# A hand-written schedule over five engines: every item of a pipelined state-space layer moved to another slot

## The chip, the cores and the metric

The kernel runs on one core of one Trainium2 chip. The metric is device time in microseconds (us) of one launch, the median of several runs.

## The reference

There are 64 images with 128 text tokens each. Everything below is float32.

```python
h = conv16x16(x) + conv_b                        # (64, 196, 192): 14 x 14 patches, 768 values each
h = h + pos_table[pos_ids]
h = concat([h, rosa(x_txt)], axis=1)             # 128 embedding rows chosen by longest suffix match: 324 tokens
a = layernorm(h)
xz = a @ W_in ; xp, z = silu(xz[:, :384]), xz[:, 384:]
x_dbl = xp @ W_x                                 # 48 columns for dt, 16 for B, 16 for C
dt = softplus(x_dbl[:48] @ W_dt + b_dt)
for t in tokens: s = exp(dt*A)*s + (dt*xp)*B ; ys[t] = sum_n(s*C)      # 384 channels x 16 states
y = (ys + D_skip*xp) * silu(z)
m = layernorm(a + y @ W_out) * gamma + beta
h = h + m
out = h + gelu(layernorm(h) @ W0 + b0) @ W1 + b1 # 192 -> 768 -> 192
```

## The kernel before, in words

**Steps.** The batches go through a pipeline of steps (`Step`, `run`). A step scans one batch `b`. In the same step, the batch `f = b + 2` gets its front (embedding, first layernorm, first half of `W_in`), the batch `a = b + 1` gets what is ahead of its scan (second half of `W_in`, B and C, dt), and `c = b - 1` gets what is behind it (output projection, two layernorms, feed-forward). Two steps stand in a hardware loop.

**Slots.** A step has 16 slots, `for j in range(UNITS)`, and each engine's program is written out by slot, in its own order. The state update is cut into 16 units of 128 partitions x 972 columns (32 channels x 4 states by 3 blocks x 324 tokens). In its slot j each engine first does its part of the scan and then whatever `if j == ...` puts there:

- ScalarE: `decay(b, j + 2)`, three exponentials into one of two PSUM buffers `states`. It waits until `weigh(b, j)` has read that buffer (`prod_done`).
- GpSimd: `drive(b, j + 3)`, the product of `u_rep` and B into one of four `dBx` buffers.
- VectorE: `scan(b, j)`, which needs decay and drive j, and `weigh(b, j)`, the product with C into one of four `prod` buffers.
- TensorE: `sums(b, j - 1)`, three matrix products of `prod` with `fold` that add the 4 states of a partition group into `y_ps`. It waits for `weigh(b, j - 1)`. A new third of the channels begins with a product with `d_diag` (the D_skip term), in units 0, 4 and 8.

`gate(b, k)` on VectorE multiplies a third of the channels in `y_ps` with silu(z), once `sums` has done units 0 to 7, 0 to 11 or 0 to 15.

**Items and work banks.** All other matrix products are items that go through two PSUM banks (`work`, `WORK = 2`). `ORDER` lists the items in the order in which TensorE fills them, and the place in this list says which bank an item has. `begin` makes TensorE wait until the item two places before has been drained. The items are: P0, the patch embedding (24 records in the trace), drained by `embed` on VectorE; T0 and T1, transposes of `xn`, and M0 to M2, first half of `W_in` (`project`), drained by ScalarE (`turned`, `gates`); Z0 to Z2, second half of `W_in`, drained by `gates`; X1 and X0, the products for dt and for B and C; D0 to D2, the product with `W_dt`, drained by Abs and Relu on ScalarE; O0 and O1, the output projection (`to_tokens`, 18 records), drained by `mixed` on VectorE; U0 and U1, transposes, and F0 to F5, the wide layer, drained by `turned` and `hidden`; G0 and G1, the narrow layer (36 records), drained by `output` on VectorE.

**Where the items stand before (slot of TensorE / slot of the drain).** O 0/1, Z 0/1, X 3/3, D 4/4, U 8/8, F 9 and 10/9 and 10, P0 11/12, G 12 and 13/14, T 14/14, M 15/15. Silu over all of `xz` stands in ScalarE's slot 2, the softplus in its slots 4 to 6 (Ln with its two table loads in 6), Gelu with its two table loads in slot 11. `normalise` stands in slots 3 (first norm behind the scan), 7 (second) and 13 (front). GpSimd has `norm` in slots 2, 6 and 13, the softplus repair (`corr`, `dt`) and `u` in slots 7 and 8, and the text rows in slots 3, 4 and 10.

**The DMA queue.** SyncE (SP) issues in one order: save B and C and load them spread over the partitions (`bcr`), save `dt` to DRAM and load it spread (`dt_rep`, four chunks), the same for `u` (`u_rep`), the next image, the outputs, the last chunks. GpSimd issues the two indirect loads of the text.

Of the kernel before, what the change touches and what calls it, by code (L numbers as in the profile page):

```python
# [11 lines left out]
P = 128  # L12
# [12 lines left out]

FRONT = {"P": 1, "T": 2, "M": 3}
AHEAD = {"Z": 3, "X": 2, "D": 3}
# [47 lines left out]
class Step:  # L75


    def __init__(self, batch, first, front=True, ahead=True, scan=True, behind=True):
        self.batch, self.front, self.ahead, self.scan, self.behind = batch, front, ahead, scan, behind
        kinds = (FRONT if front else {}) | (AHEAD if ahead else {}) | (BEHIND if behind else {})  # L80
        self.items = {x: first + i for i, x in enumerate(x for x in ORDER if x[0] in kinds)}
        self.first, self.end = first, first + len(self.items)
# [14 lines left out]
def build(nc, img_d, txt_d, convw_d, convb_d, pos_d, posid_d, emb_d, win_d, wx_d, wdt_d, bdt_d, alog_d, dskip_d,  # L97
# [24 lines left out]
    with ExitStack() as ctx:  # L122
# [28 lines left out]
        b1 = sb("b1", [P, C])  # L151
        row_table = sb("row_table", [P, NB], I32)
# [55 lines left out]
        posted = sem("posted")  # L208
# [7 lines left out]
        silu_done = sem("silu_done")  # L216
        gelu_done = sem("gelu_done")
# [22 lines left out]
        h2b_done = sem("h2b_done")  # L240
# [11 lines left out]
        EMBED = Step(Batch(-2), 0, ahead=False, scan=False, behind=False)  # L252
        PRE = Step(Batch(-1), EMBED.end, scan=False, behind=False)
        FIRST = Step(Batch(0), PRE.end, behind=False)

        def odd(it):
            return Step(Batch(1, it), FIRST.end)

        def even(it):
            return Step(Batch(2, it), odd(it).end)  # L260

        LOOPS = NB // 2 - 2
        REST = Step(Batch(NB - 3), FIRST.end + LOOPS * 2 * len(ORDER))
        NEXT = Step(Batch(NB - 2), REST.end, front=False)
        LAST = Step(Batch(NB - 1), NEXT.end, front=False, ahead=False)
        POST = Step(Batch(NB), LAST.end, front=False, ahead=False, scan=False)
        assert FIRST.end % WORK == 0

        def run(eng, step):
            step(EMBED)  # L270
            step(PRE)
            step(FIRST)
            with eng.Fori(0, LOOPS) as it:
                step(odd(it))
                step(even(it))
            step(REST)
            step(NEXT)
            step(LAST)
            step(POST)

# [50 lines left out]
        def _(sp):  # L331
# [45 lines left out]
            def step(s, load=True):  # L377
                f, a, b, c = s.batch.plus(2), s.batch.plus(1), s.batch, s.batch.plus(-1)
# [11 lines left out]


# [22 lines left out]
                if s.front and load:  # L414
                    bank, uses = s.work("P0")
                    wait_sp(filled[bank], uses + 1)
                    sp.dma_start(img[:, f.par, 0:KT * NPATCH], img_d[f.plus(2).index()].rearrange("p k t -> p (k t)"))\
                      .then_inc(img_in[f.par], 16)
                if s.behind:
                    for g in range(2):  # L420
                        bank, uses = s.work(f"G{g}")
                        wait_sp(drained[bank], uses + 1)
                    sp.dma_start(out_d[c.index(), 0:NPATCH, :].rearrange("(t p) c -> p t c", p=TP),
                                 obuf[0:TP, c.par, 0:2, :]).then_inc(out_stored[c.par], 16)
                    sp.dma_start(out_d[c.index(), NPATCH:NTOK, :], obuf[:, c.par, 2, :])\
                      .then_inc(out_stored[c.par], 16)
                if s.ahead:
# [7 lines left out]
            step(FIRST)  # L435
            with sp.Fori(0, LOOPS - 1) as it:
                step(odd(it))
                step(even(it))
            first = FIRST.end + (LOOPS - 1) * 2 * len(ORDER)
            step(Step(Batch(NB - 5), first))  # L440
            step(Step(Batch(NB - 4), first + len(ORDER)), load=False)
            step(REST, load=False)
            step(NEXT)
            step(LAST)
            step(POST)
            for q in range(2):
                sp.wait_ge(out_stored[q], 32 * (NB // 2) + 1)

        @block.gpsimd
        def _(pool):  # L450
# [26 lines left out]
            link(nc.gpsimd.memset(ones, 1.0))  # L477
            link(nc.gpsimd.memset(far, FAR))
# [41 lines left out]
            def step(s):  # L520
                f, a, b, c = s.batch.plus(2), s.batch.plus(1), s.batch, s.batch.plus(-1)
                for j in range(UNITS):
# [6 lines left out]
                    if j == 2 and s.behind:  # L529
                        norm(c, 1)  # L530
                    if j == 3 and s.front:
# [9 lines left out]
                    if j == 4 and s.front:  # L541
# [3 lines left out]
                                                bounds_check=V - 1, oob_is_err=False).then_inc(emb_in, 16)  # L545
                    if j == 4 and s.behind:
# [4 lines left out]
                        nc.gpsimd.tensor_tensor(res[:], xn2[:], h_post[:, c.par], ALU.add).then_inc(h2_done, 1)  # L551
                    if j == 6 and s.behind:
                        norm(c, 2)
                        nc.gpsimd.tensor_tensor(h_post[:, c.par], res[:], b1[:, None, :].broadcast_to([P, 3, C]),
                                                ALU.add).then_inc(h2b_done, 1)
# [13 lines left out]
                    if j == 9 and s.scan:  # L569

                        wait_drained(pool, s, 7)
# [493 lines left out]
```

## Time and profile before

| | |
|---|---|
| median of 3 runs | 4982.06 us (4980.31 to 4985.32) |
| profiled execution | 4982.27 us, span 4980.5 us |
| mean granted TensorE clock | 0.836 of full |
| TensorE products busy | 3674.4 us, 74% |
| VectorE busy | 3833.6 us, 77% |
| ScalarE busy | 3331.6 us, 67% |
| GpSimd busy | 3750.2 us, 75% |

The names in the profile are PE for TensorE, PEld for its weight loads, DVE for VectorE, ACT for ScalarE, POOL for GpSimd and SPq for the DMA queue of SyncE. A row names the line of the kernel, the tile written and the tiles read. A float32 product shows as two records. L937 is `scan`, L947 `weigh`, L954 `gate`, L963 `embed`, L971 the sums of `mixed` and `output`, L606 `decay`, L613 `normalise`, L622 `gates`, L697 Gelu, L741 and L740 `sums`, L754 `project`, L817 P0, L773 `to_tokens`, L516 `drive`. "idle before <-releaser" is how long the engine had stood still and what ended it.

### The profile page before, as it was taken

The numbers are of one execution on the slowest core, as the hardware profiler recorded it, in microseconds if no ns is written. First come the engines' busy times: TensorE is split into PE (matmuls) and PEld (weight loads), VectorE is DVE, ScalarE is ACT, GpSimd is POOL, SyncE is SP. The second block draws the span as 40 slices with busy tenths as digits, with TensorE's granted clock in tenths as the row PEclk, the third lists the DMA queues.
The fourth block names the chain that finished last, engine by engine and source line by source line (L and its number), as shares of the span: only waits on it lengthen the run. The fifth ranks groups of instructions, "written<-read, shape, count | busy, mean of one in ns | idle before, by whom it ended". The sixth has DMA issues, their size and how long they took to land.

```text
span 4980.5 us, 64070 instructions
## 1 busy us (share of the span) xinstructions
PE 3674.4 (74%) x16549; PEld 2041.0 (41%) x16549; DVE 3833.6 (77%) x3768; ACT 3331.6 (67%) x5957; POOL 3750.2 (75%) x2785
## 2 busy tenths in 40 slices
PE   3577777777777777777777777777777777777776
PEld 2243443443443443443443443443443443443433
DVE  5677877778778778777778777778777778778775
ACT  1567667667667677676677677677677677676673
POOL 3778778778777787787787787787787787787774
PEclk9788888888888888888888888888888888888887
DMA  2332232232232232332332332332332332322320
GB/s 55 112 105 85 99 105 84 97 107 83 95 112 77 97 115 74 100 115 72 101 112 74 103 107 77 105 106 79 105 105 79 105 102 82 105 93 91 100 86 25
DMA packets 194639, 464.60 MB, mean 93 GB/s; under 512 B 30357, under 2 KB 103892, under 8 KB 194608
## 3 DMA queue, kind: packets, MB, share of 16 engines
q1 hardware_dynamic: 189008, 463.57, 28.3%
q0 software_dynamic: 5600, 0.67, 0.1%
q8 instruction: 13, 0.21, 0.0%
q14 instruction: 18, 0.15, 0.0%
HBM read 388.14 MB, written 82.18 MB: 94 GB/s over the span
## 4 chain that ended last, share of the span: by engine, by line
PE 38%; ACT 22%; DVE 20%; issue 14%; POOL 3%; DMA 1%; DVEq 1%; SPq 0%; ACTq 0%; POOLq 0%
PE work L754 19%; DVE states L937 10%; ACT states L606 9%; PE y_ps L741 6%; PE work L817 5%; DVE big L947 4%; PE work L793 3%; ACT xn L613 3%; DVE stats L927 2%; PE y_ps L740 2%; PE work L762 2%; ACT L651 2%; ACT L684 2%; ACT L680 2%; ACT corr L679 1%
## 5 line engine op out<-in xcount | busy, mean ns | idle before, releaser
L516 POOL TENSOR_TENSOR big<-big,bcr 128x972 f32<-128x972 f32 x1024 | 2303.7, 2255 | 759.3 <-DVE states L937 574.0
L937 DVE TENSOR_TENSOR_SCAN states<-states,big 128x972 f32<-128x972 f32 x1024 | 2233.9, 2182 | 256.8 <-ACT states L606 256.8
L606 ACT ACTIVATE states<-big,A 128x324 f32<-128x324 f32 x3072 | 1471.0, 521 | 851.0 <-DVE big L947 849.4
L741 PE MATMUL y_ps<-big,fold 128*32 128x324 f32 x6144 | 1031.9, 527 | 326.1 <-DVE big L947 326.1
L947 DVE TENSOR_TENSOR big<-states,bcr 128x972 f32<-128x972 f32 x1024 | 1191.4, 1163 | 71.1 <-DVE states L937 7.3
L754 PE MATMUL work<-xT,w_in 96*128 96x324 f32 x1536 | 654.1, 586 | 213.5 <-ACT xz L622 132.3
L754 PEld LDWEIGHTS work<-xT,w_in 96*128 96x128 f32 x1536 | 376.6, 257 | 495.2 <-ACT xz L622 164.7
L741 PEld LDWEIGHTS y_ps<-big,fold 128*32 128x32 f32 x6144 | 222.1, 119 | 850.9 <-DVE big L947 481.5
L954 DVE TENSOR_TENSOR yz<-y_ps,xz 128x324 f32<-128x324 f32 x192 | 94.0, 490 | 549.7 <-PE y_ps L741 549.7
L762 PE MATMUL work<-ident,xn 98*96 98x98 f32 (+1 forms) x768 | 134.7, 330 | 454.0 <-ACT xn L613 454.0
L754 PE MATMUL work<-x2T,w 96*128 96x324 f32 x1536 | 459.4, 449 | 0.6 <-ACT x2T L641 0.6
L628 ACT ACTIVATE gT<-work,b 128x324 f32<-128x324 f32 x384 | 203.6, 530 | 334.7 <-PE work L754 328.2
L773 PE MATMUL work<-w,gT 128*128 128x192 f32 x2304 | 415.0, 335 | 11.5 <-ACT gT L697 11.5
L773 PEld LDWEIGHTS work<-w,gT 128*128 128x128 f32 x2304 | 377.6, 192 | 78.3 <-ACT gT L697 45.2
L754 PEld LDWEIGHTS work<-x2T,w 96*128 96x128 f32 x1536 | 287.1, 194 | 197.5 <-issue 91.5
L622 ACT ACTIVATE xz<-work 128x324 f32<-128x324 f32 x384 | 160.4, 434 | 267.9 <-PE work L754 267.8
L762 PEld LDWEIGHTS work<-ident,xn 98*96 98x96 f32 (+1 forms) x768 | 95.3, 162 | 547.1 <-issue 322.3
L817 PE MATMUL work<-convw,img 128*128 128x192 f32 x1536 | 272.4, 335 | 6.1 <-issue 6.0
L817 PEld LDWEIGHTS work<-convw,img 128*128 128x128 f32 x1536 | 253.6, 193 | 39.8 <-issue 39.8
L793 PE MATMUL work<-xz,w_dt_rows 128*48 128x324 f32 x384 | 166.6, 587 | 108.2 <-ACT xz L654 108.2
L773 PE MATMUL work<-w_out,yz 128*128 128x192 f32 x1152 | 207.9, 336 | 44.7 <-DVE yz L954 44.7
L927 DVE BATCH_NORM_STATS2 stats<-res 128x6 f32<-128x192 f32 x384 | 112.6, 349 | 152.6 <-POOL res L551 146.0
(123 smaller groups left out, 4336.2 us busy)
## 6 DMA issues: line engine op xcount, KB each, us to landing
big<-dt_blocks SPq DMA_DIRECT2D x256, 486.0 KB, 5.2
big<-u_blocks SPq DMA_DIRECT2D x256, 486.0 KB, 4.4
bcr<-bc_rows SPq DMA_DIRECT2D x128, 648.0 KB, 4.9
img<-img_dram SPq DMA_DIRECT2D x64, 588.0 KB, 7.1
u_blocks<-u SPq DMA_DIRECT2D x256, 121.5 KB, 3.8
dt_blocks<-dt SPq DMA_DIRECT2D x256, 121.1 KB, 2.4
out_dram<-obuf SPq DMA_DIRECT2D x64, 147.0 KB
out_dram<-obuf SPq DMA_DIRECT2D x64, 96.0 KB
```

What stands on the lines that cost most here:

```text
L516: nc.gpsimd.tensor_tensor(rows3(dBx[:, r, :]), rows3(u_rep[:, chunk, :]), bcr[:, b.par, 0, q, None, :].broadcast_to([P, ROWS, NTOK]), ALU. ...
L606: last = nc.scalar.activation(states[:, buf, t], dt_rep[:, chunk, t], ACT.Exp, scale=A[:, e, q:q + 1])
L628: nc.scalar.activation(gT[:, m, :], bank[:, 0:NTOK], ACT.Identity, bias=b0[:, m:m + 1])\
L741: last = nc.tensor.matmul(y[BLOCK * i:BLOCK * i + BLOCK, :], fold[:], prod[:, j % PRODS, r * NTOK:(r + 1) * NTOK], start=False, stop=(q == ...
L754: last = nc.tensor.matmul(bank[:, 0:NTOK], weights[:, k, n0:n0 + P], x[:, k, :], start=(k == 0), stop=(k == 1))
L762: last = nc.tensor.transpose(bank[0:CH, t0:t0 + n], x[0:n, t, k * CH:(k + 1) * CH], ident[0:n, 0:n])
L773: last = nc.tensor.matmul(bank[:, i * C:(i + 1) * C], x[:, k, t0:t0 + P], weights[:, k, :], start=(k == 0), stop=(k == n - 1))
L793: last = nc.tensor.matmul(bank[0:n, 0:NTOK], rows_of[:, k, :], xz[:, a.par, k, :], start=(k == 0), stop=(k == KD - 1))
L817: last = nc.tensor.matmul(bank[:, t * C:(t + 1) * C], img[:, f.par, t0:t0 + P], convw[:, k, :], start=(k == 0), stop=(k == KT - 1))
L927: nc.vector.bn_stats(stats[:, which, t, :], x[:, t, :]).then_inc(stat_done[which], 1)
L937: nc.vector.tensor_tensor_scan(states[:, buf, 0:UNIT], states[:, buf, 0:UNIT], dBx[:, j % DRIVES, :], 0.0, ALU.mult, ALU.add).then_inc(sca ...
L947: nc.vector.tensor_tensor(rows3(prod[:, r, :]), rows3(states[:, buf, 0:UNIT]), bcr[:, b.par, 1, q, None, :].broadcast_to([P, ROWS, NTOK]), ...
```

## The change

Every item gets another slot. The table gives TensorE's slot / the drain's slot.

| item | before | after |
|---|---|---|
| X | 3/3 | 0/0 |
| O | 0/1 | 1/2 |
| D | 4/4 | 3/4 |
| P0 | 11/12 | 4/6 |
| Z | 0/1 | 7/7 |
| U, F | 8 to 10 | 8 to 10 |
| T | 14/14 | 11/11 |
| M | 15/15 | 12/12 |
| G | 12, 13/14 | 13/slot 0 of the next step |

Silu was one operation over all of `xz` of one batch, in slot 2. Now one pair of table loads in slot 14 serves two batches: the M half of `f` (`silu_done`) and the Z half of `a` (`gate_done`), in two operations. The gates on VectorE stand ahead of the scans 1, 9 and 13, where they stood behind the scans 0, 8 and 12. The last sum (`output`) and the output stores stand in slot 0 of the next step (`out`, a new last step `OUT`), and read `res` instead of `h_post`. The bias `b1` was added to `h_post` by GpSimd; now TensorE adds it to G with a product of a row of ones and `b1`. GpSimd's text rows start in slot 0, its `norm` calls are in slots 3, 6 and 7, and `h_post` and `x_post` are made in slots 2 and 5 with a semaphore each. The loop holds steps 2 and 3, and two steps stand ahead of it that are written out.

```diff
-ORDER = (["O0", "O1", "Z0", "Z1", "Z2", "X1", "X0", "D0", "D1", "D2", "U0", "U1"] + [f"F{m}" for m in range(6)]
-         + ["P0", "G0", "G1", "T0", "T1", "M0", "M1", "M2"])
+ORDER = (["X1", "X0", "O0", "O1", "D0", "D1", "D2", "P0", "Z0", "Z1", "Z2", "U0", "U1"] + [f"F{m}" for m in range(6)]
+         + ["T0", "T1", "M0", "M1", "M2", "G0", "G1"])
...
 # SyncE
+                if s.out:
+                    for item in (2, 1):
+                        bank, uses = s.work(item)
+                        wait_sp(drained[bank], uses + 1)
+                    sp.dma_start(out_d[e.index(), 0:NPATCH, :]...).then_inc(out_stored[e.par], 16)
+                    sp.dma_start(out_d[e.index(), NPATCH:NTOK, :], obuf[:, e.par, 2, :])...
                 if s.ahead:
...
+                if s.front and load:
+                    ... img load, waits for P0 filled
+                if s.ahead:
                     for chunk in range(CHUNKS):
                         wait_sp(dt_in[chunk], b.count(16, 16))
...
 # GpSimd
+                    if j == 2 and s.scan:
+                        wait_alone(pool, xn_done, b.count(3, 3))
+                        nc.gpsimd.tensor_tensor(h_post[:, b.par], h[:, b.par], beta..., ALU.add).then_inc(h_posted, 1)
+                    if j == 3 and s.behind:
+                        norm(c, 1)
...
+                    if j == 5 and s.scan:
+                        nc.gpsimd.tensor_copy(x_post[:], xn[:, b.par]).then_inc(x_posted, 1)
                     if j == 6 and s.behind:
                         norm(c, 2)
-                        nc.gpsimd.tensor_tensor(h_post[:, c.par], res[:], b1..., ALU.add).then_inc(h2b_done, 1)
+                    if j == 7 and s.front:
+                        norm(f, 0)
...
 # ScalarE
-                    if j == 1 and s.ahead:
-                        if s.behind:
-                            act.wait_ge(y_read, c.count(KD, KD))
-                        gates(a, "Z", KD)
-                    if j == 2 and s.ahead:
-                        nc.scalar.preload_act_table_set("silu_and_others")
-                        ...
-                        nc.scalar.activation(xz[:, a.par], xz[:, a.par], ACT.Silu).then_inc(silu_done, 1)
-                        nc.scalar.preload_act_table_set("exp_and_others")
...
                     if j == 7 and s.behind:
                         normalise(c, 2, res, xn2, xn2_done)
+                    if j == 7 and s.ahead:
+                        if s.behind:
+                            act.wait_ge(y_read, c.count(KD, KD))
+                        gates(a, "Z", KD)
                     if j == 8 and s.behind:
                         turned("U", x2T)
+                    if j == 8 and s.front:
+                        wait(act, x_posted, s.batch.count(1, 1))
+                        normalise(f, 0, h[:, f.par], xn[:, f.par], xn_done)
...
+                    if j == 12 and s.front:
                         if s.scan:
-                            act.wait_ge(fold_done, s.batch.count(UNITS, 3 * QUADS))
+                            act.wait_ge(fold_done, s.batch.count(UNITS, 2 * QUADS + 1))
                         gates(f, "M", 0)
+                    if j == 14 and (s.front or s.ahead):
+                        nc.scalar.preload_act_table_set("silu_and_others")
+                        ...
+                            nc.scalar.activation(xz[:, f.par, 0:KD], xz[:, f.par, 0:KD], ACT.Silu).then_inc(silu_done, 1)
+                            nc.scalar.activation(xz[:, a.par, KD:2 * KD], ..., ACT.Silu).then_inc(gate_done, 1)
+                        nc.scalar.preload_act_table_set("exp_and_others")
...
 # TensorE, to_tokens
+                        if bias is not None:
+                            nc.tensor.matmul(bank[:, i * C:(i + 1) * C], ones_row[:], bias, start=True, stop=False)
...
+                    if j == 7 and s.ahead:
+                        project("Z", range(3), w_in, xT, KD)
...
+                    if j == 13 and s.behind:
+                        pe.wait_ge(gelu_done, c.count(1, 1))
+                        to_tokens("G", gT, w1, KH, 0, b1[0:1, :])
+                        to_tokens("G", gT, w1, KH, 1, b1[0:1, :])
...
 # VectorE
                 for j in range(UNITS):
+                    if j == 1 and s.behind:
+                        gate(c, 2)
+                    if j == 9 and s.scan:
+                        gate(s.batch, 0)
+                    if j == 13 and s.scan:
+                        gate(s.batch, 1)
                     if s.scan:
                         scan(s.batch, j)
+                    if j == 0 and s.out:
+                        output()
+                    if j == 2 and s.behind:
                         mixed()
                     if j == 5 and s.behind:
                         second()
+                    if j == 6 and s.front:
                         embed()
```

## Rows read from the trace of the kernel before

**Rows 1.** The page's busy line: busy us, share of the span, instructions.

```profile
PE 3674.4 (74%) x16549; PEld 2041.0 (41%) x16549; DVE 3833.6 (77%) x3768; ACT 3331.6 (67%) x5957; POOL 3750.2 (75%) x2785
```

**Rows 2.** Waits of VectorE (DVE): us in total, times, longest us.

```profile
DVE yz L954 <- PE y_ps L741: 549.7, 127, 5.9
...
DVE states L937 <- ACT states L606: 256.8, 193, 18.7
...
DVE stats L927 <- POOL res L551: 146.0, 64, 6.3
```

**Rows 3.** Timeline, VectorE: scan(b, 0) of the second batch and of the sixty-third.

```profile
208.65 2.18 DVE L937 TENSOR_TENSOR_SCAN states<-states,big 128x972 f32<-128x972 f32 x1
...
4792.81 2.18 DVE L937 TENSOR_TENSOR_SCAN states<-states,big 128x972 f32<-128x972 f32 x1
```

**Rows 4.** Timeline, VectorE, one step: start us, us, what, idle before.

```profile
2450.73 0.49 DVE L954 TENSOR_TENSOR yz<-y_ps,xz 128x324 f32<-128x324 f32 x1 [5.53 <-PE y_ps L741]
2451.15 0.55 DVE L963 TENSOR_TENSOR h<-work,pos 128x384 f32<-128x384 f32 x1
...
2452.94 1.14 DVE L947 TENSOR_TENSOR big<-states,bcr 128x972 f32<-128x972 f32 x1
2454.00 2.18 DVE L937 TENSOR_TENSOR_SCAN states<-states,big 128x972 f32<-128x972 f32 x1
...
2457.37 2.18 DVE L937 TENSOR_TENSOR_SCAN states<-states,big 128x972 f32<-128x972 f32 x1
```

**Rows 5.** Timeline, ScalarE (ACT), the same step.

```profile
2417.44 0.51 ACT L668 ACTIVATE th<-work,b_dt 128x324 f32<-128x324 f32 x1
2417.85 0.51 ACT L670 ACTIVATE relu<-work,b_dt 128x324 f32<-128x324 f32 x1
...
2423.42 1.42 ACT L606 ACTIVATE states<-big,A 128x324 f32<-128x324 f32 x3
2424.78 1.00 ACT L679 ACTIVATE corr<-th 128x972 f32<-128x972 f32 x1
...
2429.42 1.44 ACT L606 ACTIVATE states<-big,A 128x324 f32<-128x324 f32 x3
2430.80 1.41 ACT L613 ACTIVATE xn<-res,shift,rstd 128x192 f32<-128x192 f32 x3
...
2447.14 1.28 ACT L694 ACT_TABLE_LOAD   x1
2448.44 1.82 ACT L697 ACTIVATE gT<-gT 128x1944 f32<-128x1944 f32 x1
```

**Rows 6.** Timeline, TensorE (PE), one step, the first batch, and a late step.

```profile
2404.12 1.36 PE L754 MATMUL work<-xT,w_in 96*128 96x324 f32 x4 [2.10 <-ACT xz L622]
...
2437.40 3.68 PE L754 MATMUL work<-x2T,w 96*128 96x324 f32 x12
...
2445.83 4.17 PE L817 MATMUL work<-convw,img 128*128 128x192 f32 x24
...
187.96 1.30 PE L741 MATMUL y_ps<-big,fold 128*32 128x324 f32 x6 [2.07 <-DVE big L947]
189.19 5.42 PE L817 MATMUL work<-convw,img 128*128 128x192 f32 x24
...
4731.67 2.53 PE L754 MATMUL work<-xT,w_in 96*128 96x324 f32 x4 [2.03 <-ACT xz L622]
```

**Rows 7.** Timeline, GpSimd (POOL), the same step.

```profile
2414.67 1.39 POOL L548 TENSOR_TENSOR xn<-xn,gamma 128x576 f32<-128x576 f32 x1 [2.07 <-ACT xn L613]
...
2436.64 2.24 POOL L568 TENSOR_TENSOR u<-xz,dt 128x972 f32<-128x972 f32 x1 [0.17 <-POOL dt L565]
...
2452.85 2.29 POOL L516 TENSOR_TENSOR big<-big,bcr 128x972 f32<-128x972 f32 x1 [2.84 <-DMA big<-u_blocks]
```

**Rows 8.** Windows around the transposes U; the figure behind the busy times is PEclk.

```profile
2430.00:2432.00 2.00, 0.00 (x0) 0.00 (x0) 1.40 (x2) 2.00 (x5) 2.00 (x1) 0.50 0.00 0
...
2438.00:2440.00 2.00, 2.00 (x9) 1.42 (x8) 1.90 (x2) 0.53 (x1) 2.00 (x2) 1.00 0.89 195
```

More of the change, by code:

```diff
@@ L75, with __init__ @@
 class Step:
-    def __init__(self, batch, first, front=True, ahead=True, scan=True, behind=True):
+    def __init__(self, batch, first, front=True, ahead=True, scan=True, behind=True, out=True):
         self.batch, self.front, self.ahead, self.scan, self.behind = batch, front, ahead, scan, behind
+        self.out = out
         kinds = (FRONT if front else {}) | (AHEAD if ahead else {}) | (BEHIND if behind else {})
@@ L435, in _ @@
             step(FIRST)
+            step(SECOND)
             with sp.Fori(0, LOOPS - 1) as it:
+                step(even(it))
                 step(odd(it))
[L438 to L442, printed above, removed]
+            first = SECOND.end + (LOOPS - 1) * 2 * len(ORDER)
+            step(Step(Batch(NB - 4), first), load=False)
+            step(Step(Batch(NB - 3), first + len(ORDER)), load=False)
             step(NEXT)
@@ L528, in step @@
                         drive(a, n - UNITS)
[L529 to L531 removed]
+                    if j == 0 and s.front:
                         wait_alone(pool, txt_copied, f.count(1, 0))
@@ L663, in step @@
                         nc.scalar.activation(bc[:], bank[0:2 * NS, 0:NTOK], ACT.Copy).then_inc(drains(s, "X0"), 1)
+                    if j == 3 and s.behind:
+                        normalise(c, 1, res, xn2, mixed_done)
                     if j == 4 and s.ahead:
@@ L764, in turn, with to_tokens @@
                         last.then_inc(full, 1)
-                def to_tokens(item, x, weights, n, g):
+                def to_tokens(item, x, weights, n, g, bias=None):
                     tiles = ((0, 1), (2,))[g]
@@ L771, in to_tokens @@
                         t0 = TOK[t][0]
+                        if bias is not None:
+                            nc.tensor.matmul(bank[:, i * C:(i + 1) * C], ones_row[:], bias, start=True, stop=False)
                         for k in range(n):
-                            last = nc.tensor.matmul(bank[:, i * C:(i + 1) * C], x[:, k, t0:t0 + P],
-                                                    weights[:, k, :], start=(k == 0), stop=(k == n - 1))
+                            last = nc.tensor.matmul(bank[:, i * C:(i + 1) * C], x[:, k, t0:t0 + P], weights[:, k, :],
+                                                    start=(k == 0 and bias is None), stop=(k == n - 1))
                     last.then_inc(full, 1)
@@ L801, in step @@
                                              start=True, stop=True).then_inc(full, 1)
+                    if j == 4 and s.front:
+                        pe.wait_ge(img_in[f.par], f.plus(2).pair_count(16))
+                        bank, full = begin(s, "P0")
+                        for t in range(2):
+                            for k in range(KT):
+                                t0 = k * NPATCH + t * TP
+                                last = nc.tensor.matmul(bank[:, t * C:(t + 1) * C], img[:, f.par, t0:t0 + P],
+                                                        convw[:, k, :], start=(k == 0), stop=(k == KT - 1))
+                        last.then_inc(full, 1)
+                    if j == 7 and s.ahead:
+                        project("Z", range(3), w_in, xT, KD)
                     if j == 8 and s.behind:
@@ L1000, in step @@
                         second()
-                    if j == 8 and s.scan:
-                        gate(s.batch, 0)
-                    if j == 12 and s.scan:
-                        gate(s.batch, 1)
-                    if j == 12 and s.front:
+                    if j == 6 and s.front:
                         embed()
-                    if j == 14 and s.behind:
-                        output()
                     if s.scan:
```

157 lines of the change are left out of this document (65 added, 92 removed).

## The prediction

> **What bounds the kernel now.** I read the page's busy line first [rows 1]: no engine is above 77% of the span, so the question is not which engine is fullest but who waits. The groups of waits answer that [rows 2]: VectorE waits 549.7 us in `gate` for TensorE's sums, 256.8 us in `scan` for ScalarE's decays and 146.0 us in `second` for GpSimd. That is 952.5 us, 14.9 us for each of 64 batches. The two step starts of [rows 3] are 61 steps apart: (4792.81 - 208.65) / 61 = 75.15 us a step. So VectorE has about 60.3 us of work in a step and 14.9 us of waits. The timeline of VectorE [rows 4] prices a slot: 3.37 us from scan to scan, of which 1.06 from the start of `weigh` to the next scan. Sixteen slots are 53.9 us; `mixed`, `second`, `embed`, `output` and the gates are the rest.
>
> The reader is to see one pattern. ScalarE's other work of slot j stands behind `decay(b, j+2)`, which waits for `weigh(j)`. TensorE's work of slot j starts one slot earlier, when `weigh(j-1)` is done. There are two work banks, so the third item of a group of three (D2, Z2, F2, M2) waits until ScalarE has drained the first. TensorE then stands idle in the middle of its slot, and the sums of the next slot stand behind that item. The trace shows this idle ahead of Z2: 2.10 us [rows 6]. Today nothing waits for the sums behind Z2, but `gate(b, 1)` waits 5.53 us for sums that stand behind F and P0 [rows 4].
>
> **What the change costs by itself.** VectorE keeps every instruction. A gate ahead of a scan costs its whole 0.42 us (start of yz to start of h, [rows 4]); between scan and weigh part of it is hidden in the scan's 2.2 us. That is 0 to 0.6 us a step; I take 0.1, so 60.4 us of work. GpSimd loses one addition, and was not the bound. ScalarE's one Silu of 1.8 us becomes two halves of about 1.0 (the 972-wide operation in [rows 5] takes 1.00); it keeps six table loads of 1.28. TensorE gains three bias products, six records of 192 columns at 4.17 / 24 = 0.174 us [rows 6]: 1.0 us a step. Loads of dt and u: from the product `u` on GpSimd to the first drive fed by its rows take 2452.85 - 2436.64 = 16.2 us [rows 7]. In the walk below that product starts some 11.5 us after weigh(6), so its rows are usable at 28, and the next batch's first scan comes at 40: hidden, with 9 us to spare after the drive. The image load goes ahead of dt's saves on the SP queue, but P0 is filled before weigh(6) and dt is done 11 us after it, so it delays nothing. The output stores go to the next step, ahead of the saves of B and C; `output` is in slot 0, before X0 is drained, so these wait for nothing new.
>
> **The walk of one step, wait by wait.** w4 is the end of weigh(4), and so on; durations are from [rows 4] to [rows 6]. TensorE's clock: granted 0.50 of full (1.2 GHz) after the idle ahead of the transposes, and 1.00 again some 5 us after they began [rows 8].
> (a) Slot 6, `embed` waits for P0. D2 stands in TensorE's slot 3, ahead of sums(3) and P0, and needs D0 drained, which is ScalarE's slot 4: w4 + 1.36 (decay) + 0.85 (Abs and Relu) + 0.05. TensorE has then idled some 7 us. D2 1.0, sums(3) 1.25 (1.30 a group at the low clock), P0 5.2 (5.42 right behind one low-clock sum, 4.17 at the full clock): filled at w4 + 9.7. VectorE's scan(6) ends at w4 + 3.4 + 1.3 (`second` with its wait; `embed`'s moments take 1.24 too, start of h to start of big, less 0.55) + 2.2 = w4 + 6.9. Wait 2.8 us. Bounds: all at the full clock 0.5; P0 wholly at the low one (0.35 a record) 6.
> (b) Slot 9, `gate(b, 0)` waits for sums(7), which now stand behind Z2. ScalarE's burst with Ln takes 6.0 from the start of decay(8) to that of decay(9) (2423.42 to 2429.42, [rows 5]); then decay 1.38, `normalise` 1.31, the copy of Z0 0.4: w6 + 9.1. Z2 at the low clock 2.4 (its four records took 2.53 once, 1.36 at the full clock), sums(7) 1.25: w6 + 12.8. VectorE is there at w6 + 6.7. Wait 6.1 us; both at the full clock 4.5. Today slot 9 loses only 0.6, to a decay. This is the largest term: the Z copies stand right behind ScalarE's latest point of the step.
> (c) Slot 14 waits for its decay. The gate lets scan(9) start at w6 + 13.2. The transposes U, sums(8), F0 and F1 (1.2 an item, [rows 6]) follow to 18.5; F2 waits for F0's copy behind decay(11); with sums(9) and (10) F5 is copied at 24.5. Then decay(13) 1.4, T's copies 0.7, Gelu with its loads 4.4, decay(14) 1.4: w6 + 32.5, against a VectorE ready at 30.5. Wait 2.0.
> (d) Slot 15. M2 waits for M0's copy behind that decay and runs at the low clock; decay(15) ends at w6 + 37.0 against 35.9. Wait 1.1; the step ends at w6 + 40.4.
> (e) Slots 0 and 1. M2 ends at w6 + 35.2; sums(12) 1.25, G with bias 7.8 (42 records, three of them slow), three more sums 2.05: w6 + 46.3, 5.9 us into the new step. `output` waits for G1, `gate(c, 2)` for sums(15): 2.1 us together, instead of some 3.4 for `gate(c, 2)` now.
> (f) Slot 2, `mixed` waits for O. scan(1) starts at 6.35 into the step, scan(2) one slot later, and ends at 11.9. X (twelve records at 0.31), sums(0) with its diagonal product 1.35, O's 18 records 3.15, follow the sums at 5.9 and end at 14.0; the first of `mixed`'s two sums needs O0 alone and hides some: 1.8 us.
> (g) Slot 5, `second`: after `normalise` GpSimd's two operations of 1.39 [rows 7]: 0.3 us, instead of 2.3.
> `gate(b, 1)` has its sums ahead of M now: nothing, instead of 5.5. The sum of waits is 2.8 + 6.1 + 2.0 + 1.1 + 2.1 + 1.8 + 0.3 = 16.2. A step: 60.4 + 16.2 = 76.6, against 75.15, so +1.5 us, 61 times: +90. Outside those 61 steps (396 us today) the first batch loses some 3 us to (a) and (b), the last two gain 10, as P0 and the wait for G are gone, and the tail gets 1 of bias: -6. At the start X no longer waits for Z, but `norm(f, 0)` on GpSimd stands ahead of the softplus repair; I take these as even. The profiled execution took 4982.27 us (span 4980.5, 1.8 around it) and lies on the median of the runs, 4982.06. 4982.27 + 90 - 6 = 5066; I say 5065.
>
> At (b) a page bears on Z2. The row has 2.53 us for its four records at the low clock, with the first weights already loaded. The Trainium skill, "TensorE: Matmul & The Clock Gate", sections "Step-by-step: what each phase is for" and "Wait — 56ns, not 53.3ns?", has weights load under running matmuls and a slow matmul spaced by its columns over 1.2 GHz. An estimate by that page is 4 x 324 / 1.2 = 1.1 us for Z2, and the total would be some 80 us lower, close to no change. The row decides, as it is the same product.
>
> **The rivals.** A change of 0.2% is about what a measurement of this kernel can tell from none.
> *The clock stays up* (other side). With the full clock throughout (a) falls to 0.5, (b) to 4.5, (d) to 0.1 and (e) to 1.0: waits of 10.2, a step of 70.6, 61 x -4.5 - 6 = -281, about 4700. For it: TensorE ran a Z2 at the full clock after 2.10 us of idle. Against it: another Z2 after 2.03 us was slow [rows 6], and the idles in (a) and (b) are 6 to 7 us. It decides as soon as it takes 1.5 us off the waits. Chance 0.10 in full, 0.07 for enough of it to end faster.
> *Sums pass a waiting Z2.* If sums(7) ran while Z2 waits for its bank, (b) would be only the decay's 0.5: a step of 71.0, about 4725. Against it: in the steps I read, the sums behind Z2 start only once Z2 has run. Chance 0.04. The same page, in "Step-by-step: what each phase is for", has matmuls in program order and only weight loads pulled ahead; by that rule this rival does not exist.
> *The low clock for longer.* P0 and G wholly slow: +3.2 in (a), +3 in (e), a step near 82, about 5400; half of that gives 5230. For it: an idle in each of TensorE's slots 3, 7 and 12. Against: it came back after some 5 us of work. Chance 0.15.
> *The walk errs elsewhere*: a wait hides another, or Z2 costs its full-clock 1.36 (-1.1 a step, 5000). Even 0.05, faster 0.05.
> *The forecast*, waits of 15.2 to 18: 0.54, own range 5000 to 5180.
>
> **How the numbers follow.** Slower 0.54 + 0.15 = 0.69, same 0.05, faster 0.10 + 0.07 + 0.04 + 0.05 = 0.26. The range leaves out the full-clock end and the wholly slow end: 4840 to 5230.
>
> **What would show it.** In the profile after: one large wait of `gate` a step, some 6 us in slot 9, and none at `gate(b, 1)`; `embed` waits some 3 us for P0 in each step; the wait of `second` almost gone; a mean granted clock at or under today's. The forecast is wrong if ScalarE drains Z0 before weigh(8) ends, if P0 runs at the full clock, or if VectorE's waits for ScalarE are larger than (c) and (d) together.

## The result, and the profile after

The changed kernel takes 5384.18 us (median of 4 runs, 5383.68 to 5385.40), the kernel before 4983.63 (4 runs): a ratio of 1.0805, interval 1.0786 to 1.0824. It is slower by 401 us, where the forecast had +83 and a range that ended at 5230. The sign was right, the size was not.

The busy line of the page of the changed kernel answers to [rows 1]; the second line is the chain of work that ended last, by engine.

```profile
PE 3981.6 (74%) x16933; PEld 2292.1 (43%) x16933; DVE 3871.3 (72%) x3768; ACT 3350.0 (62%) x6023; POOL 3669.8 (68%) x2722
...
PE 58%; ACT 18%; DVE 13%; issue 10%; POOL 0%; ACTq 0%; DMA 0%; DVEq 0%; SPq 0%; POOLq 0%
```

VectorE, ScalarE and GpSimd do what they did. TensorE is busy for 307 us more, although only 384 records were added, and more than half of the chain that sets the end is TensorE's. The mean granted clock says why: 0.792, against 0.836 before. With two levels, 0.50 and 1.00, that is 42% of the span at the low one (2239 of 5382 us) instead of 33% (1634 of 4981).

VectorE's waits after, for [rows 2]: us in total, times, longest us.

```profile
DVE yz L967 <- PE y_ps L752: 425.1, 126, 6.4
DVE h L976 <- PE work L819: 310.4, 64, 26.0
DVE obuf L985 <- PE work L786: 279.5, 125, 28.5
DVE states L949 <- ACT states L612: 220.6, 125, 2.4
...
DVE stats L939 <- POOL res L567: 35.8, 64, 6.3
```

The wait for GpSimd in `second` fell from 146.0 to 35.8 us, and that of `gate` from 549.7 to 425.1. In exchange `embed` waits 310.4 us for P0 (40.3 before) and `output` 279.5 us for G (33.3 before).

VectorE's timeline of one step, for [rows 4]; a step now runs from the scan at 2403.26 to the one at 2485.19.

```profile
2403.26 2.19 DVE L949 TENSOR_TENSOR_SCAN states<-states,big 128x972 f32<-128x972 f32 x1 [2.28 <-ACT states L612]
...
2408.01 2.19 DVE L949 TENSOR_TENSOR_SCAN states<-states,big 128x972 f32<-128x972 f32 x1 [1.28 <-ACT states L612]
...
2415.54 0.56 DVE L985 TENSOR_TENSOR obuf<-work,res 128x384 f32<-128x384 f32 x1 [1.97 <-PE work L786]
2418.21 0.36 DVE L985 TENSOR_TENSOR obuf<-work,res 128x192 f32<-128x192 f32 x1 [2.11 <-PE work L786]
...
2427.06 0.56 DVE L985 TENSOR_TENSOR res<-work,x_post 128x384 f32<-128x384 f32 x1 [1.10 <-PE work L786]
...
2440.19 0.88 DVE L939 BATCH_NORM_STATS2 stats<-res 128x6 f32<-128x192 f32 x3 [0.48 <-POOL res L567]
...
2449.12 0.56 DVE L976 TENSOR_TENSOR h<-work,pos 128x384 f32<-128x384 f32 x1 [4.48 <-PE work L819]
...
2465.17 0.50 DVE L967 TENSOR_TENSOR yz<-y_ps,xz 128x324 f32<-128x324 f32 x1 [6.36 <-PE y_ps L752]
...
2485.19 2.19 DVE L949 TENSOR_TENSOR_SCAN states<-states,big 128x972 f32<-128x972 f32 x1 [2.26 <-ACT states L612]
```

The figure in brackets is the idle time ahead of the instruction. This step takes 81.93 us, the mean over 61 steps is 81.78; before it was 75.15. So +6.6 us, 61 times, is +404 of the 401.9 us by which the span grew.

TensorE's timeline of the same step, for [rows 6]: M2 and G, D2 and P0, then Z2, each with what stands behind it.

```profile
2403.64 2.53 PE L765 MATMUL work<-xT,w_in 96*128 96x324 f32 x4 [3.80 <-ACT xz L628]
2406.10 1.30 PE L752 MATMUL y_ps<-big,fold 128*32 128x324 f32 x6
2407.33 1.00 PE L784 MATMUL work<-b,ones_row 1*128 1x192 f32 x2
2408.26 4.21 PE L786 MATMUL work<-w,gT 128*128 128x192 f32 x12
2412.40 0.96 PE L784 MATMUL work<-b,ones_row 1*128 1x192 f32 x2
2413.29 2.22 PE L786 MATMUL work<-w,gT 128*128 128x192 f32 x12
...
2440.01 1.44 PE L811 MATMUL work<-dt_rows,w_dt 48*128 48x324 f32 x2 [7.05 <-ACT relu L666]
2441.38 1.30 PE L752 MATMUL y_ps<-big,fold 128*32 128x324 f32 x6
2442.61 6.47 PE L819 MATMUL work<-convw,img 128*128 128x192 f32 x24
...
2461.28 2.53 PE L765 MATMUL work<-xT,w_in 96*128 96x324 f32 x4 [6.04 <-ACT xz L628]
2463.74 1.30 PE L752 MATMUL y_ps<-big,fold 128*32 128x324 f32 x6
```

And the windows behind M2, for [rows 8]; the third figure from the end is the granted clock.

```profile
2404.00:2406.00 2.00, 2.00 (x4) 0.82 (x3) 1.90 (x2) 0.00 (x0) 0.41 (x1) 0.50 0.00 0
...
2410.00:2412.00 2.00, 2.00 (x8) 1.96 (x7) 1.90 (x3) 1.99 (x3) 1.66 (x1) 0.50 0.41 159
2412.00:2414.00 2.00, 2.00 (x8) 1.21 (x7) 1.57 (x1) 1.97 (x3) 1.13 (x5) 0.70 0.00 0
2414.00:2416.00 2.00, 2.00 (x13) 1.55 (x11) 0.46 (x1) 1.32 (x3) 1.97 (x2) 1.00 0.01 0
```

The third item of each group of three stands behind an idle of 3.80, 7.05 or 6.04 us and runs at the low clock, as forecast. But the clock doesn't come back some 5 us after work resumed: the windows have it at 1.00 only 9.6 us after M2's start. All of the first product group of G is slow, 4.21 us against 2.22. G with its bias takes 10.8 us (2407.33 to 2418.10) instead of 7.8, and P0 6.4 instead of 5.2.

### The profile page after: what moved, and what is told of

It is laid out like the page before. It is cut to its first block, busy times and chain, and to the rows that moved or that the text cites. A ratio compares the mean times of both kernels' runs of the same rounds, so it can differ in the third digit from the quotient of the medians.

```text
span 5382.4 us, 64759 instructions
## 1 busy us (share of the span) xinstructions
PE 3981.6 (74%) x16933; PEld 2292.1 (43%) x16933; DVE 3871.3 (72%) x3768; ACT 3350.0 (62%) x6023; POOL 3669.8 (68%) x2722
## 4 chain that ended last, share of the span: by engine, by line
PE 58%; ACT 18%; DVE 13%; issue 10%; POOL 0%; ACTq 0%; DMA 0%; DVEq 0%; SPq 0%; POOLq 0%
PE work L765 14%; PE work L786 14%; PE y_ps L752 10%; PE work L819 8%; ACT states L612 6%; DVE states L949 6%; PE work L800 4%; DVE big L959 3%; PE work L784 3%; PE y_ps L751 2%; DVE stats L939 2%; PE work L811 2%; ACT xn L619 2%; ACT L699 2%; ACT L680 2%
## 5 line engine op out<-in xcount | busy, mean ns | idle before, releaser
L949 DVE TENSOR_TENSOR_SCAN states<-states,big 128x972 f32<-128x972 f32 x1024 | 2233.2, 2181 | 248.9 <-ACT states L612 220.6
L752 PE MATMUL y_ps<-big,fold 128*32 128x324 f32 x6144 | 965.3, 518 | 191.3 <-DVE big L959 191.3
L765 PEld LDWEIGHTS work<-xT,w_in 96*128 96x128 f32 x1536 | 337.0, 236 | 903.4 <-ACT xz L628 676.3
L786 PE MATMUL work<-w,gT 128*128 128x192 f32 x2304 | 555.7, 405 | 0.0
L786 PEld LDWEIGHTS work<-w,gT 128*128 128x128 f32 x2304 | 485.6, 239 | 66.7 <-issue 66.7
L811 PE MATMUL work<-dt_rows,w_dt 48*128 48x324 f32 x384 | 180.8, 585 | 441.5 <-ACT relu L666 441.5
L819 PEld LDWEIGHTS work<-convw,img 128*128 128x128 f32 x1536 | 391.6, 280 | 71.0 <-issue 71.0
L819 PE MATMUL work<-convw,img 128*128 128x192 f32 x1536 | 410.4, 449 | 6.1 <-issue 6.0
L967 DVE TENSOR_TENSOR yz<-y_ps,xz 128x324 f32<-128x324 f32 x192 | 94.5, 492 | 425.2 <-PE y_ps L752 425.1
L811 PEld LDWEIGHTS work<-dt_rows,w_dt 48*128 48x128 f32 x384 | 75.4, 229 | 521.2 <-ACT relu L666 475.3
L985 DVE TENSOR_TENSOR obuf<-work,res 128x384 f32<-128x384 f32 (+1 forms) x128 | 58.5, 458 | 279.5 <-PE work L786 279.5
L976 DVE TENSOR_TENSOR h<-work,pos 128x384 f32<-128x384 f32 x64 | 35.7, 558 | 310.4 <-PE work L819 310.4
L504 POOL TENSOR_SCALAR veps<-mv 128x3 f32<-128x3 f32 x192 | 47.4, 247 | 247.3 <-DVE mv L942 241.7
```

Source lines behind the costliest of these rows:

```text
L752: last = nc.tensor.matmul(y[BLOCK * i:BLOCK * i + BLOCK, :], fold[:], prod[:, j % PRODS, r * NTOK:(r + 1) * NTOK], start=False, stop=(q == ...
L765: last = nc.tensor.matmul(bank[:, 0:NTOK], weights[:, k, n0:n0 + P], x[:, k, :], start=(k == 0), stop=(k == 1))
L786: last = nc.tensor.matmul(bank[:, i * C:(i + 1) * C], x[:, k, t0:t0 + P], weights[:, k, :], start=(k == 0 and bias is None), stop=(k == n ...
L811: nc.tensor.matmul(bank[:, 0:NTOK], w_dt[:, k * P:(k + 1) * P], dt_rows[:], start=True, stop=True).then_inc(full, 1)
L819: last = nc.tensor.matmul(bank[:, t * C:(t + 1) * C], img[:, f.par, t0:t0 + P], convw[:, k, :], start=(k == 0), stop=(k == KT - 1))
L949: nc.vector.tensor_tensor_scan(states[:, buf, 0:UNIT], states[:, buf, 0:UNIT], dBx[:, j % DRIVES, :], 0.0, ALU.mult, ALU.add).then_inc(sca ...
```

## The experiments

Twelve kernels were run, all but one made from the changed kernel. Ratios are against the kernel before in the same session, and "per step" is a difference over 61 steps.

**1. The bias products.**

```
-    to_tokens("G", gT, w1, KH, 0, b1[0:1, :])
-    to_tokens("G", gT, w1, KH, 1, b1[0:1, :])
+    to_tokens("G", gT, w1, KH, 0)
+    to_tokens("G", gT, w1, KH, 1)
```

> The changed kernel with the three bias products of G left out (the output lacks b1). Theory A, the chain M2, sums(12), G, output and gate(c, 2) is what a step waits for, and TensorE is at the low clock there: the products take 0.93 + 0.89 + 0.52 = 2.3 us of it in the profile after, so a step loses 2.3 us, the launch some 140: about 5240. Theory B, the bias is hidden behind the scan: 5380, no change.

Measured: 5172.11 us, ratio 1.038 (1.035 to 1.041), 212 us less than with them: 3.5 us per step, though the three products hold up what follows them by only 0.93, 0.89 and 0.52 us (start to start in the rows above). The group of G in this kernel's trace:

```profile
2476.23 7.32 PE L786 MATMUL work<-w,gT 128*128 128x192 f32 x36
```

In the fastest kernel below, 36 records of this kind take 6.12 us; here they take 7.3, and with the bias products ahead they took 8.4 without counting those. So the products cost more than their own time: the records beside them are slow for longer.

**2. The largest wait, the one of `gate(b, 0)`.** Z2 goes behind the sums of slot 7.

```
     if j == 7 and s.ahead:
-        project("Z", range(3), w_in, xT, KD)
+        project("Z", range(2), w_in, xT, KD)
+    if j == 8 and s.ahead:
+        project("Z", (2,), w_in, xT, KD)
```

> The changed kernel with the third item of Z moved from slot 7 to slot 8 of TensorE, behind sums(7) and ahead of U; nothing else. Theory A, gate(b, 0) waits 6.4 us a step only because sums(7) stand behind Z2: the wait goes, and most of it stays gone, 4 to 6 us a step: 5020 to 5140. Theory B, ScalarE's slots 6 and 7 (Ln burst, normalise, Z copies) set the time and the wait of gate(b, 0) only shows it: the wait moves to scan(10), scan(14) or gate(b, 1), and a step gains 2 us at most: 5260 or more.

Measured: 5383.80 us, ratio 1.0805 (1.0774 to 1.0836): no change at all. Its waits:

```profile
DVE states L951 <- ACT states L612: 477.0, 311, 2.6
DVE obuf L987 <- PE work L786: 383.8, 127, 25.9
...
DVE yz L969 <- PE y_ps L752: 81.9, 124, 1.5
```

The 425.1 us of `gate` became 81.9, and the same time came up as waits for the decays (220.6 to 477.0) and for G (279.5 to 383.8). VectorE's largest wait was mostly a shadow. What it was a shadow of is read from the chain of the changed kernel, here from the end of ScalarE's burst with Ln to the transposes U:

```profile
2458.59 0.97 ACT states L612 x2
2459.55 1.35 ACT xn L619 x3
2460.90 0.33 ACT xz L628
2461.24 0.04 issue
2461.28 2.53 PE work L765 x4
2463.81 1.23 PE y_ps L752 x6
2465.04 1.25 PE work L773 x6
```

D2, P0, `embed`, ScalarE's burst, `normalise`, the copy of Z0, Z2, the transposes U, F, Gelu, the decay of slot 14, M2, G, X, O: the work of TensorE and ScalarE makes the step, and VectorE joins it only at a few places. Taking Z2 from in front of the sums doesn't take it from in front of U.

The zero is not quite a zero of this edit, though: effects of the clock are in it. From the start of Z2 to the start of U it is now 2.3 us instead of 3.7, as the sums of slot 7 no longer stand between them, and P0 takes 5.7 us instead of 6.5. But behind M2 the full clock came back later, and the second group of twelve of G, 2.22 us in the changed kernel, was slow too:

```profile
2409.39 3.90 PE L786 MATMUL work<-w,gT 128*128 128x192 f32 x12
```

G with its bias took 12.5 us instead of 10.8. So some 1.4 us of the 6.4 had lain in the chain, and the low clock took it back.

**3. D back in slot 4 of TensorE.**

```
-    if j == 3 and s.ahead:
+    if j == 4 and s.ahead:
         wait_drained(pe, s, "X1")
```

> The changed kernel with D moved back from slot 3 to slot 4 of TensorE, where it stood before, P0 right behind it. Theory A, the 4.5 us of embed come from D2 waiting 7 us at an idle TensorE that then runs P0 at the low clock: with 3.5 us of idle less the wait of embed falls to 1 to 3 us and P0 from 6.5 towards 4.2: 5170 to 5290. Theory B, P0 comes too late in any case because D2 needs ScalarE's slot 4: embed waits as before, 5380.

Measured: 5301.17 us, ratio 1.0639 (1.0608 to 1.067), 83 us less, a little less than theory A had as its least. The wait of `embed` fell from 310.4 to 224.4 us; the idle ahead of D2 is 1.96 us in the step read, and P0 takes 5.38 there, 5.4 to 7.1 over the steps.

**4. The clock by itself.** TensorE is given products with a matrix of zeros, added to a sum that is still open, so that they change no value. They fill the idle ahead of D2, Z2 and M2.

```
+    def spin(s, k, i, n):
+        y = y_ps[BLOCK * i:BLOCK * i + BLOCK, y_bank(s.batch, k), 0:NTOK]
+        for _ in range(n if s.scan else 0):
+            nc.tensor.matmul(y, nought[:], w_out[...][:, 0:NTOK], start=False, stop=False)
...
+    if m == 2 and item == "Z":
+        spin(s, 1, 0, 16)
+    if m == 2 and item == "M":
+        spin(s, 2, 1, 8)
...
+    if k == 2:
+        spin(s, 0, 0, 20)
```

> The changed kernel with TensorE kept busy where it idles: 20 products that add nought into y_ps ahead of D2, 16 ahead of Z2, 8 ahead of M2. Output unchanged. Theory A, the low clock after these idles is what made the changed kernel slower than forecast: the clock stays at full, P0 takes 4.2 instead of 6.5, sums(7) with Z2 2.0 instead of 3.8, G with bias 7.8 instead of 10.8: 6 to 8 us a step, 4900 to 5020, below or near the kernel before. Theory B, the waits are a matter of order alone: at most 2 us a step, 5260 or more, or slower where the added products delay the items.

Measured: 5319.38 us, ratio 1.0676 (1.0645 to 1.0707), with the granted clock at 0.972. The clock was kept, but the null products took 0.55 us each, more in all than the idles: ScalarE now waited 3.95 us or more for D2 (20 null products ahead of it, 11.1 us) and 3.85 for Z2. The time is in theory B's range, by the delay that it names last.

So once more with 9, 5 and 10 of them:

> e4_busy with the added products cut to the idle time they stand in: 10 ahead of D2, 9 ahead of Z2, 5 ahead of M2. In e4_busy they took 0.55 us each and held D2 back by 3.9 us, Z2 by 2.8 and M2 by 0.7 beyond the drain that they wait for, 7.4 us a step; its step was 79.3 us. Theory A, the low clock costs the rest: 79.3 - 7.4 = 72 us a step, 4870 to 4960, under the kernel before. Theory B, the clock rises no more with so little added, or the waits come back elsewhere: 5150 or more.

Measured: 4816.66 us (4 runs), ratio 0.9669 (0.9653 to 0.9686): 567 us less than the changed kernel, 9.3 per step, at a granted clock of 0.963. That is more than theory A gave. P0, M2 and G in its trace:

```profile
2410.88 4.17 PE L833 MATMUL work<-convw,img 128*128 128x192 f32 x24
...
2449.64 1.36 PE L777 MATMUL work<-xT,w_in 96*128 96x324 f32 x4 [0.96 <-ACT xz L630]
2451.60 0.59 PE L796 MATMUL work<-b,ones_row 1*128 1x192 f32 x2
2452.12 2.22 PE L798 MATMUL work<-w,gT 128*128 128x192 f32 x12
```

The same schedule and the same bias products, and each of these items is at its full-clock size. With the clock kept up the changed kernel is 3.3% faster than the kernel before as it stands; what the same remedy does for the kernel before is experiment 11.

**5. The bias products behind the six others.**

```
-    if bias is not None:
-        nc.tensor.matmul(bank[...], ones_row[:], bias, start=True, stop=False)
     for k in range(n):
         last = nc.tensor.matmul(...)
+    if bias is not None:
+        last = nc.tensor.matmul(bank[...], ones_row[:], bias, start=False, stop=True)
```

> The changed kernel with each bias product behind the six products of its group instead of ahead of them; same work. Leaving the bias out saved 3.3 us a step, 1.0 more than the three products took. Theory A, a one-row product ahead of the others keeps TensorE at the low clock for longer, and that is the 1.0: behind them the clock rises sooner, 5310 to 5340. Theory B, it is only the added time at the low clock, wherever it stands: 5370 to 5390.

Measured: 5176.56 us, ratio 1.039 (1.0369 to 1.0411), 208 us less, with all the arithmetic kept. Both theories missed the size: A had 44 to 74 us. Its G:

```profile
2477.01 2.91 PE L784 MATMUL work<-w,gT 128*128 128x192 f32 x12
2479.84 0.59 PE L787 MATMUL work<-b,ones_row 1*128 1x192 f32 x2
```

**6. The bias product ahead, but over 128 rows** (128 rows of b1, each by 1/128).

```
-ones_row = sb("ones_row", [1, P])
+ones_row = sb("ones_row", [P, P])
...
-link(nc.gpsimd.memset(ones_row[:], 1.0))
+link(nc.gpsimd.memset(ones_row[:], 1.0 / P))
...
-    to_tokens("G", gT, w1, KH, 0, b1[0:1, :])
-    to_tokens("G", gT, w1, KH, 1, b1[0:1, :])
+    to_tokens("G", gT, w1, KH, 0, b1[:])
+    to_tokens("G", gT, w1, KH, 1, b1[:])
```

> The changed kernel with the bias product still ahead of its group, but over all 128 rows (a tile of 1/128 times b1, which stands in all partitions) instead of one row; same columns, same result. Behind the group the one-row products cost nothing in e6_bias_last, ahead of it 3.4 us a step, and the low clock lasted 9 us instead of 5. Theory A, it is the single row that keeps the clock low: 5180. Theory B, it is a product ahead of the group in itself (its place or its time): 5380.

Measured: 5175.12 us, ratio 1.0386 (1.0365 to 1.0407), 209 us less. Its G, with a product of 192 columns in the very place of the old one:

```profile
2476.81 1.01 PE L784 MATMUL work<-b,ones_row 128*128 128x192 f32 x2
2477.61 2.75 PE L786 MATMUL work<-w,gT 128*128 128x192 f32 x12
2480.19 0.49 PE L784 MATMUL work<-b,ones_row 128*128 128x192 f32 x2
```

The group behind it takes 2.75 us instead of 4.21. The lengths of the rows of G tell in each step when the clock came back (a group of twelve takes 4.21 us at the low clock and 2.22 at the full one). Worked out so from the timelines, for 61 steps of eight kernels, the time from the start of M2 to the full clock:

| kernel | ahead of G's first group | us from M2's start to the full clock (steps) |
|---|---|---|
| changed | one-row product | 9.6 (59), 8.5, 9.4 |
| experiment 2 | one-row product | 13.2 (59), 7.8, 13.5 |
| experiment 3 | one-row product | 3.6 (6), 8.7 to 9.6 (37), 13.2 to 13.6 (18) |
| experiment 8, below | one-row product | 7.5 to 8.2 (61) |
| experiment 6 | 128-row product | 5.6 (60), 5.5 |
| experiment 5 | nothing | 5.1 to 5.8 (61) |
| experiment 1 | nothing | 5.8 (59), 5.3, 5.7 |
| experiment 9, below | nothing | 3.9 to 4.4 (30), 5.7 to 6.3 (31) |

In experiment 3 the steps differ among themselves: in six of them the clock was back before the one-row product came, in the other 55 it came back no sooner than 8.7 us. Without that product it never took over 6.3. The record of the granted clock has these returns up to 0.5 us elsewhere: 7.4 to 13.6 us with the one-row product, save those six steps, and 4.2 to 6.7 without it.

One thing to be read with care: experiments 1, 5, 6 and 8 differ in what they do to G, and yet all gain 208 to 213 us. What is not won at G is won at P0: G with bias and P0 together take 17.2 us in the changed kernel, and 13.8, 14.0 and 14.0 in experiments 1, 5 and 6 (G 7.3, 8.7, 8.0; P0 6.5, 5.3, 6.0). So the lengths of steps come in common sizes, 81.9 us for the changed kernel and experiment 2, 78.5 for these four, and a saving of one edit is not that edit's own price to the tenth. Why the sizes are common was not tried.

**7. Only M2's idle filled**, with five null products, and the bias ahead as in the changed kernel.

> The changed kernel with 5 products that add nought ahead of M2 alone, the bias products still ahead of their groups. Theory A, once the clock is up the one-row products cannot lower it: M2 takes 1.2 less, sums(12) 0.6, G with bias 7.9 instead of 10.8: 4.5 us a step, 5090 to 5130. Theory B, the one-row products bring the clock down from full too: above 5250.

Measured: 5071.94 us, ratio 1.0179 (1.0158 to 1.0199), 312 us less, 5.1 per step, 18 more than theory A had at most. Its G:

```profile
2428.74 0.59 PE L796 MATMUL work<-b,ones_row 1*128 1x192 f32 x2
2429.26 2.22 PE L798 MATMUL work<-w,gT 128*128 128x192 f32 x12
```

With the clock up when it comes, the one-row product leaves it up.

**8. Z in slot 2**, of TensorE and of ScalarE, ahead of D.

```
-AHEAD = {"X": 2, "D": 3, "Z": 3}
+AHEAD = {"X": 2, "Z": 3, "D": 3}
...
+    if j == 2 and s.ahead:
+        project("Z", range(3), w_in, xT, KD)
...
-    if j == 7 and s.ahead:
-        project("Z", range(3), w_in, xT, KD)
```

> The changed kernel with Z in slot 2 of TensorE and ScalarE (items in the order X, O, Z, D, P0), nothing else moved. Theory A, the chain of each step is Ln burst, normalise, copy of Z0, Z2, sums(7), U, F, Gelu, M, G on two engines in turn, whichever wait VectorE shows: with Z out of it the step loses the copy, Z2 and the sums at the low clock, 0.4 + 2.5 + 1.2 = 4.1 us, unlike e2_z2_behind_sums where Z2 stayed in the chain: 5080 to 5180. Theory B, the place of Z does not matter (as in e2_z2_behind_sums): 5380.

Measured: 5170.93 us, ratio 1.0379 (1.0358 to 1.04), 213 us less, 3.5 per step. Here Z2 leaves the chain, and not only its place ahead of the sums. `gate` waits 81.4 us in all, but the decays are waited for 369.7 us: of the 6.4 us that the wait showed, 3.5 were to be had, and about 1.0 of them is the clock again (G with bias 10.4 us instead of 10.8, P0 6.0 instead of 6.5).

**9. Experiments 8 and 3 together, and the bias by GpSimd** (b1 added to `res` behind `norm(c, 2)`, into a buffer that `output` then reads).

> Z in slot 2, D in slot 4, and the bias b1 added by GpSimd into h_post in slot 6 as in the kernel before. Theory A, all three pieces lie in one chain, so their prices add: 250 + 83 + 212 off 5384, about 4840, faster than the kernel before. Theory B, once the chain through TensorE and ScalarE is short, VectorE or GpSimd sets the time: 4900 to 5050.

Measured: 4858.58 us (4 runs), ratio 0.9749 (0.9733 to 0.9766). The three single effects, 212, 83 and 213, from 5384 would give 4876: they add up to within 18 us.

**10. The same with few null products**: 2 ahead of Z2, 2 ahead of D2, 6 ahead of U, 5 ahead of M2.

> e8_z2_d4_poolbias (Z in slot 2, D in slot 4, bias by GpSimd; a step of 72.8 us) with products that add nought where TensorE idles: 2 ahead of Z2, 2 ahead of D2, 6 ahead of U, 5 ahead of M2. Theory A, at the full clock P0 takes 4.1 instead of 6.9, D2 0.7 less, U with sums(8) 2.5 less, M2 and sums(12) 1.7 less, G 0.7 less: 8 us a step at most, down to VectorE's work of 61 us and ScalarE's bursts: 4350 to 4600. Theory B, the order was mended and the clock has little left to give: 4750 or more.

Measured: 4544.28 us (4 runs), ratio 0.9118 (0.9103 to 0.9134), the fastest of all. Its busy line and its largest waits:

```profile
PE 3862.2 (85%) x18429; PEld 2146.4 (47%) x18429; DVE 3863.0 (85%) x3768; ACT 3333.4 (73%) x6023; POOL 3748.6 (82%) x2787
```

```profile
DVE states L970 <- ACT states L620: 191.9, 135, 4.1
DVE h L997 <- PE work L841: 156.0, 64, 32.1
```

VectorE is at 85% of the span. TensorE issues 1880 records of nothing (623 us) and is busy for less time than in the changed kernel.

**11. The kernel before with null products**: 4 ahead of X, 6 ahead of U, 3 ahead of T.

> The kernel before with such products where its TensorE idles: 4 ahead of X, 6 ahead of U, 3 ahead of T; nothing else. Theory A, its own low clock (U with sums(8) 2.5 us, M 2.2, X 1.6) lies in its chain too: 4 to 5 us a step, 4650 to 4750. Theory B, the kernel before lost its time to order and not to the clock: 4900 or more.

Measured: 4770.92 us (4 runs), ratio 0.9575 (0.9559 to 0.9591), clock 0.898: between the two theories, nearer to A. The kernel before lost to the clock too, at least 212 us. The pair 4771 and 4817 doesn't say which schedule is better in itself, as neither is wholly rid of the low clock and the null products cost time of their own; but what the changed kernel gained by them is 355 us more (567 less 212), of the 401 between the two kernels. The other 46 us are not accounted for by these runs.

## Why the prediction was wrong

**What held.** The third item of each group waits for ScalarE's drain, and stands with 3.8 to 7.1 us of idle ahead of it. The gate of slot 9 waited 6.36 us (forecast 6.1), slot 14 2.28 (2.0), slot 15 1.28 (1.1), `mixed` 1.10 + 0.42 (1.8), `second` 0.48 (0.3), `gate(b, 1)` nothing. The decays together, 3.5 us, are above the 3.1 of (c) and (d), which the forecast had named as a sign of being wrong. VectorE's work is 61.1 us a step (60.4), what lies outside the 61 steps gave -2 (-6), and the mean clock is under that of before.

At (b) the estimate by the Trainium skill, "TensorE: Matmul & The Clock Gate", section "Wait — 56ns, not 53.3ns?", was 1.1 us for Z2. The trace after has 2.53 us again, with 2.46 from its start to that of the sums. The row decides, as it did.

**The step that failed** is the size of the low clock's stretch: "1.00 again some 5 us after they began", carried from the transposes U in [rows 8] to two other places.
- In (e) it gave G with bias three slow records and 7.8 us. Measured: some 16 slow records and 10.8 us, and waits of 4.4 instead of 2.1. Experiments 1, 5, 6 and the table show what lengthened the stretch: the one-row product ahead, a part of the change that the forecast had priced by its columns alone, 1.0 us a step. Its own rows take 2.3, and taking it away gives 3.5.
- In (a) it gave P0 5.2 us. Measured: 6.4, with D2 at 1.44 instead of 1.0, and a wait of 4.5 instead of 2.8. No one-row product stands there; the full clock came back 7.1 us after D2's start here, 4.9 in experiment 5, 3.8 to 7.1 over the steps of experiment 3. The 5 us was one case of several, taken from one step. Why the stretch varies at this place no run shows.

The trace of the kernel before had another case that was not read. In 31 of its 61 steps Z2 ran at the low clock, and the full clock came back 6.5 us after its start; here one of them, with a window behind it (the third figure from the end is the clock):

```profile
2328.79 2.53 PE L754 MATMUL work<-xT,w_in 96*128 96x324 f32 x4 [2.13 <-ACT xz L622]
...
2334.00:2336.00 2.00, 1.63 (x12) 0.34 (x6) 1.90 (x2) 1.99 (x2) 2.00 (x1) 0.67 0.01 0
```

These two make 4.0 of the 4.6 us by which the waits exceed the forecast (20.8 against 16.2). The rival "low clock for longer", with a chance of 0.15, named the mechanism. Its time, near 5400, fits by some luck: P0 and G were not wholly slow but about half of P0's 24 records and 16 of the 42 of G with bias, and by its own terms its step is 76.6 + 3.2 + 3 = 82.8 us, which gives 5440, and half of it 5255, not 5400 and 5230. "It came back after some 5 us of work" was the only row against it, and the range stopped short of even the half. The bound that the text had itself worked out, P0 and G wholly slow, should have stayed in the range.

**A reasoning that failed without showing in the sum.** (b) was called the largest term, a wait of 6.1 us caused by Z2 ahead of the sums. The wait was there, with 6.36 us, but experiment 2 took it away and the time stayed to within 0.4 us; some 1.4 us a step had lain in the chain, and the clock took them back. The wait was for the most part the shadow of a chain through TensorE and ScalarE, and a walk that sums VectorE's waits gets the total right only as long as all of them belong to the same chain. Taking Z out of that chain altogether gave 3.5 us (experiment 8), not 6.

**The other rivals.** "The clock stays up" was worked out at 4700; with it nearly up experiment 4 has 4817, null products included. In the changed kernel the clock didn't stay up; that experiment shows what was at stake, 567 us. "Sums pass a waiting Z2" didn't occur; the sums start at 2463.74, behind Z2. The Trainium skill, "TensorE: Matmul & The Clock Gate", section "HAM oscillation — how this bites in real kernels", tells of a kernel whose TensorE waits for data in each iteration and starts each one at the low clock. This trace agrees: 0.50 after the waits ahead of M2, D2 and Z2, and 42% of the span in all.

## What to carry to other kernels

Where TensorE runs at two clocks, its idles are part of its work: ask of each reordering which long items come right behind an idle, price them wholly at the low clock for one bound, and keep that bound in the range until rows of several places speak against it. Price an edit on the chain that sets the end and not by the largest wait, which can vanish with nothing gained in the total. A few null products in the idles, sized below them (16, 8 and 20 made 5319 us, 9, 5 and 10 made 4817), are a cheap test of how much a kernel loses to the clock, and here a remedy.

## What the runs showed of the hardware

- A one-row product (1 x 192 columns, fp32) ahead of G while the clock is low: full clock 7.5 to 13.6 us after M2's start in 238 of 244 steps (in six the clock was back before the product came). The same product over 128 rows, or none: 3.9 to 6.3. Once the clock is up it does no harm (experiment 7).
- Products with zero weights keep the granted clock up: 0.963 and 0.972, against 0.792.
- A one-row product is no cheaper than one of 128 rows: at the full clock a pair took 0.59 us against 0.49, each read ahead of the next group.
